# A macaron block with a selective scan: order of the replicates, and softplus's last products on GpSimd

**Profiler page.** One profiled execution on the slowest core, in us unless ns is written; L12 is line 12 of the kernel. 1 busy time (PEld: TensorE's weight loads), 2 busy tenths in 40 slices (PEclk: granted clock), 3 DMA queues, 4 the chain that ended last, 5 costly groups with the idle time before them and its releaser, 6 DMA issues. The chain is left out here.

```text
span 960.5 us, 8466 instructions
## 1 busy us (share of the span) xinstructions
PE 753.4 (78%) x2296; PEld 324.7 (34%) x2296; DVE 690.3 (72%) x1263; ACT 499.2 (52%) x924; POOL 440.1 (46%) x388
## 2 busy tenths in 40 slices
PE   0566497779879888897899887988789888778638
PEld 0232143224423343344333443344334333333212
DVE  0340387679967996789777986799678978899522
ACT  1146253746575556646664657555654656444312
POOL 0000444484546545644447444654465456656200
PEclk9988597779889988998799988998899899968958
DMA  4201400131033202330034103320233011302011
GB/s 138 99 1 55 131 0 1 56 102 30 1 122 110 55 1 100 87 101 0 1 131 129 26 1 122 110 55 1 89 106 81 1 56 49 82 1 88 12 55 44
DMA packets 32959, 58.38 MB, mean 61 GB/s; under 512 B 6064, under 2 KB 15504, under 8 KB 32912
## 3 DMA queue, kind: packets, MB, share of 16 engines
q1 hardware_dynamic: 31760, 56.15, 19.5%
q10 hardware_dynamic: 1152, 1.70, 0.5%
HBM read 38.70 MB, written 2.36 MB: 43 GB/s over the span
## 5 line engine op out<-in xcount | busy, mean ns | idle before, releaser
L1029 POOL TENSOR_TENSOR pS<-hS,Crep 128x512 f32<-128x512 f32 x256 | 325.6, 1276 | 338.0 <-DVE hS L798 337.8
L798 DVE TENSOR_TENSOR_SCAN hS<-aS,pU 128x512 f32<-128x512 f32 x256 | 309.6, 1210 | 0.0
L422 PE MATMUL pA<-stk,rep_sel 128*128 128x512 f32 x256 | 169.7, 663 | 97.5 <-ACT aS L594 97.0
L790 DVE TENSOR_TENSOR pU<-pU,Brep 128x512 f32<-128x512 f32 x256 | 176.3, 689 | 62.0 <-PE pU L431 61.9
L594 ACT ACTIVATE aS<-pA,a_neg 128x512 f32<-128x512 f32 x256 | 173.4, 677 | 34.7 <-PE pA L422 33.6
L637 ACT ACTIVATE hid<-tS 128x512 f32<-128x512 f32 x144 | 90.7, 630 | 159.2 <-DVE tS L901 158.6
L401 PE MATMUL pAcc<-hid,w2T 128*128 128x512 f32 x288 | 150.9, 606 | 1.1 <-ACT hid L637 1.0
L431 PE MATMUL pU<-stk,rep_sel 128*128 128x512 f32 x256 | 117.7, 460 | 18.0 <-DMA stk<-lo 11.7
L422 PEld LDWEIGHTS pA<-stk,rep_sel 128*128 128x128 f32 x256 | 53.4, 209 | 208.9 <-ACT aS L594 174.5
L901 DVE SCALAR_TENSOR_TENSOR tS<-bank_w,wbc 128x512 f32<-128x512 f32 x64 | 43.5, 680 | 72.4 <-PE bank_w L395 52.7
L395 PE MATMUL bank_x<-xnT_x,w1T 128*128 128x512 f32 x144 | 80.7, 643 | 5.8 <-DVE tS L901 4.4
(11 more groups left out here) (144 smaller groups left out, 817.0 us busy)
## 6 DMA issues: line engine op xcount, KB each, us to landing
wbc<-w_dram SPq DMA_DIRECT2D x64, 512.0 KB, 4.8
stk<-lo SPq DMA_DIRECT2D x64, 128.0 KB, 2.3
stk<-hi_dt SPq DMA_DIRECT2D x32, 128.0 KB, 2.3
stk<-hi_du SPq DMA_DIRECT2D x32, 128.0 KB, 2.3
x_in<-in_x SPq DMA_DIRECT2D x8, 256.0 KB, 7.0
out<-x SPq DMA_DIRECT2D x8, 256.0 KB, 2.6
hS<-in_rep_sel ACTq DMA_DIRECT2D x2, 256.0 KB, 6.9
w1T<-in_w1T ACTq DMA_DIRECT2D x2, 256.0 KB, 8.9
```

What stands on the lines that cost most here:

```text
L422: pe.matmul(pA[:], rep_sel[:, s, :], stk[0][h][:, q, :], start=True, stop=True).then_inc(dtrep_ok, 1)
L790: dve.tensor_tensor(pU[g % 3][:], pU[g % 3][:], Brep[p][:], ALU.mult).then_inc(b_ok, 1)
L798: dve.tensor_tensor_scan(hS[k % 4][:], aS[k % 4][:], pU[g % 3][:], 0.0, ALU.mult, ALU.add).then_inc(h_ok, 1)
L1029: pool.tensor_tensor(pS[k % 8][:], hS[k % 4][:], Crep[p][:], ALU.mult).then_inc(p_ok, 1)
```

**Starting point.**

| what | before |
|---|---|
| time, median of 3 runs (lowest to highest) | 966.87 us (963.7 to 969.98) |
| the profiled execution's own time | 962.25 us |
| span of that execution | 960.5 us |
| mean granted TensorE clock | 0.875 of full speed |
| TensorE matmul busy | 753.4 us (78%) |
| VectorE busy | 690.3 us (72%) |
| ScalarE busy | 499.2 us (52%) |
| GpSimd busy | 440.1 us (46%) |
| GpSimd's product with C, 128x512, x256 | 1276 ns each |

**Reference program.**

```python
x = x + 0.5 * ffn(layernorm(x))        # 8 experts, top 2 of 8 by sigmoid weights, squared relu, plus a shared expert
x = x + mamba(layernorm(x))
x = x + 0.5 * ffn(layernorm(x))

def mamba(x):                          # 256 inner channels, 16 states
    out = rmsnorm(x, norm_w)
    x_branch, z_branch = split(out @ in_proj_w.T)
    x_conv = silu(conv_b + sum(pad(x_branch)[:, k:k + L] * conv_w[:, k] for k in range(4)))
    dt_low, B, C = split(x_conv @ x_proj_w.T)
    dt = softplus(dt_low @ dt_proj_w.T + dt_proj_b)
    # step by step over the 512 tokens:  h = exp(dt * A) * h + (dt * u) * B ;  y = sum(h * C)
    y = selective_scan(x_conv, dt, -exp(A_log), B, C, D) * silu(z_branch)
    return rmsnorm(y @ out_proj_w.T + x, norm_f_w)
```

**Modification.** TensorE's replicate of dt stood at the end of a slot, three slots ahead; it now stands at the start of the next slot, behind the replicate of dt*u, two ahead. The last two of softplus's passes on VectorE become two products on GpSimd, behind one more pass of ScalarE that scales the logarithm; the steps that use dt come later by a slot or two. The convolution's second half has a bank of its own, and the z products come after it, in slot 16. Four products of the middle norm go from VectorE to GpSimd. The last sum of a finished sequence is added by VectorE one slot later, first in its side steps.

```diff
-        Y_TAP = ((14, 14, 14, 14), (15, 15, 15, 16))
-        Y_Z, Y_SILU, Y_XP = (14, 15), 17, 19
-        Y_DT, Y_EX, Y_LG, Y_TM, Y_HI = (20, 21), 21, 22, 24, 25
-        Y_DT2, Y_DTU, Y_SPLIT = (24, 24), (25, 26), (26, 27)
+        Y_TAP = ((14, 14, 14, 14), (15, 15, 15, 15))
+        Y_Z, Y_SILU, Y_XP = (16, 16), 17, 19
+        Y_DT, Y_EX, Y_LG, Y_TM, Y_HI = (20, 21), 21, 22, 24, 26
+        Y_DT2, Y_DTU, Y_SPLIT = (25, 25), (26, 27), (27, 29)
...
+        conv_bank = (bank["x"], pAcc)
...
         # TensorE, side_slot
-                                elif s == 0:
-                                    pe.wait_ge(xz_ok, m * HV + h)
-                                last = pe.matmul(bank["x"][:, s:L], tapT[:, TAPS - 1 - s, h * P:(h + 1) * P], xmT[:, 0:L - s],
+                                last = pe.matmul(conv_bank[h][:, s:L], tapT[:, TAPS - 1 - s, h * P:(h + 1) * P], xmT[:, 0:L - s],
...
-                            pe.matmul(pAcc[:], inzT[:, h * P:(h + 1) * P], xmT[:], start=True, stop=True).then_inc(zfull_ok, 1)
+                            pe.wait_ge(xz_ok, m * HV + h + 1)
+                            pe.matmul(conv_bank[h][:], inzT[:, h * P:(h + 1) * P], xmT[:], start=True, stop=True).then_inc(zfull_ok, 1)
...
         # TensorE, iteration
                     if k + 2 < NT:
                         replicate_dtu(n, k + 2)
+                        replicate_dt(n, k + 2)
                     elif more(n):
                         replicate_dtu(n + 1, k + 2 - NT)
+                        replicate_dt(n + 1, k + 2 - NT)
...
                     side_slot(k, n, p, parts)
-                    if k + A_PE < NT:
-                        replicate_dt(n, k + A_PE)
-                    elif more(n):
-                        replicate_dt(n + 1, k + A_PE - NT)
...
         # ScalarE, slot Y_LG
-                        act.activation(dt_[:], dt_[:], ACT.Square, bias=sp_b[:, 0:1], scale=SP_S).then_inc(sq2_ok, 1)
+                        act.activation(dt_[:], dt_[:], ACT.Square, bias=sp_b[:, 0:1], scale=SP_S).then_inc(spq_ok, 1)
+                        act.activation(lg[:], lg[:], ACT.Identity, bias=sp_k[:, 0:1], scale=SP_L).then_inc(sq2_ok, 1)
...
         # VectorE, side_slot (the add of the last sum moves to its head, at slot W_ADD = 2)
-                    if k == Y_NORM:
-                        dve.tensor_tensor(q_y[:], rstd["y"][:], rstd["y"][:], ALU.mult).then_inc(rsq_ok, 1)
-                        dve.tensor_tensor(q_y[:], q_y[:], var_["y"][:], ALU.mult).then_inc(qy_ok, 1)
-                    if k == Y_XM:
-                        dve.tensor_tensor(s_y[:], r_y[:], rstd["y"][:], ALU.mult).then_inc(s_ok, 1)
-                        dve.tensor_tensor(nb["y"][:], mean_["y"][:], s_y[:], ALU.mult).then_inc(nb_ok["y"], 1)
-                    if k == Y_TM:
-                        dve.scalar_tensor_tensor(dt_[:], lg[:], SP_L, dt_[:], ALU.mult, ALU.subtract).then_inc(spl_ok, 1)
-                        dve.scalar_tensor_tensor(dt_[:], dt_[:], SP_K, ab[:], ALU.add, ALU.mult).then_inc(sp_ok, 1)
...
         # GpSimd, side_slot (the norm's four products stand here too, in slots Y_LN and Y_NORM)
+                    if k == Y_TM:
+                        pool.wait_ge(spq_ok, m + 1)
+                        pool.wait_ge(sq2_ok, m + 1)
+                        pool.tensor_tensor(dt_[:], lg[:], dt_[:], ALU.subtract).then_inc(spl_ok, 1)
+                        pool.wait_ge(spl_ok, m + 1)
+                        pool.tensor_tensor(dt_[:], dt_[:], ab[:], ALU.mult).then_inc(sp_ok, 1)
```

More of the change, by code:

```diff
@@ L40 @@
 SP_S, SP_C, SP_K, SP_L = 0.036874836084725714, -1.1298120519975388, 2.276475185078262, -0.49999745917974786
-UX, UG, UW = 18, 2, 14
+UX, UG, UW = 16, 2, 14
 GR = 2 * TT
@@ L79, in build_program @@
         sp_b = sb("sp_b", [P, 1])
+        sp_k = sb("sp_k", [P, 1])
         C = ("w", "x")
@@ L189, in build_program @@
         ln_ok = sem("ln"); qy_ok = sem("qy"); lq_ok = sem("lq"); ry_ok = sem("ry"); xm_ok = sem("xm"); rsq_ok = sem("rsq")
-        xmT_ok = sem("xmT"); xz_ok = sem("xz"); zfull_ok = sem("zfull"); zc_ok = sem("zc"); silu_ok = sem("silu")
+        xmT_ok = sem("xmT"); xz_ok = sem("xz"); conv_full = [sem(f"conv_full{h}") for h in range(HV)]; zfull_ok = sem("zfull"); zc_ok = sem("zc"); silu_ok = sem("silu")
         dbl_ok = sem("dbl"); B_ok = sem("B"); C_ok = sem("C")
-        ab_ok = sem("ab"); rl_ok = sem("rl"); ex1_ok = sem("ex1"); lg_ok = sem("lg"); sq1_ok = sem("sq1"); sq2_ok = sem("sq2")
+        ab_ok = sem("ab"); rl_ok = sem("rl"); ex1_ok = sem("ex1"); lg_ok = sem("lg"); sq1_ok = sem("sq1"); sq2_ok = sem("sq2"); spq_ok = sem("spq")
         spl_ok = sem("spl"); sp_ok = sem("sp"); dt_ok = sem("dt"); dtu_ok = sem("dtu")
@@ L218, in build_program @@
         UG_T, UG_GATE = 0, 1
-        UX_MM, UX_FIN, UY_T, UY_XZ, UY_DTL, UY_DT, UY_B, UY_C = 0, 9, 10, 11, 13, 14, 16, 17
+        UX_MM, UX_FIN, UY_T, UY_DTL, UY_DT, UY_B, UY_C = 0, 9, 10, 11, 12, 14, 15
         X_FIN, X_STACK = 10, 2
@@ L227, in build_program @@
         Y_LN, Y_NORM, Y_XM, Y_T, Y_RES = 10, 11, 12, 13, 14
-        Y_TAP = ((14, 14, 14, 14), (15, 15, 15, 16))
-        Y_Z, Y_SILU, Y_XP = (14, 15), 17, 19
-        Y_DT, Y_EX, Y_LG, Y_TM, Y_HI = (20, 21), 21, 22, 24, 25
-        Y_DT2, Y_DTU, Y_SPLIT = (24, 24), (25, 26), (26, 27)
+        Y_TAP = ((14, 14, 14, 14), (15, 15, 15, 15))
+        Y_Z, Y_SILU, Y_XP = (16, 16), 17, 19
+        Y_DT, Y_EX, Y_LG, Y_TM, Y_HI = (20, 21), 21, 22, 24, 26
+        Y_DT2, Y_DTU, Y_SPLIT = (25, 25), (26, 27), (27, 29)
         Y_B, Y_C = 23, 24
         W_Y1, W_OUT, W_OT, W_R, W_MS, W_X2 = 2, 3, 4, 5, 5, 6
-        W_ST, W_NORM, W_XN, W_T, W_SWT, W_FIN = 8, 9, 10, 11, 18, 1
+        W_ST, W_NORM, W_XN, W_T, W_SWT, W_FIN, W_ADD = 8, 9, 10, 11, 18, 1, 2
         W_E = (22, 23, 24, 25, 26, 27, 28, 29, 30)
@@ L244, in build_program @@
         Y0_SLOT, SUM_LAG = 19, 5
-        A_PE, A_ACT = 3, 2
         def flat(x):
@@ L263, in schedule, with finished @@
             side(NB, 0, ("w",))
-        def finished(k, n):
-            if k == W_FIN and n >= 2:
+        def finished(k, n, slot):
+            if k == slot and n >= 2:
                 return n - 2
@@ L273, in build_program @@
         block = ctx.enter_context(nc.Block())
-        N_FIRST, N_SP, N_ACT, N_MEMSET, N_SETUP = 4, 15, 8, 2, 8
+        N_FIRST, N_SP, N_ACT, N_MEMSET, N_SETUP = 4, 15, 8, 3, 9
         @block.sync
@@ L504, in side_slot @@
                     weight_rows(parts)
-                q = finished(k, n)
+                q = finished(k, n, W_FIN)
                 if q is not None:
@@ L518, in side_slot @@
                                     pe.wait_ge(xmT_ok, m + 1)
-                                elif s == 0:
-                                    pe.wait_ge(xz_ok, m * HV + h)
-                                last = pe.matmul(bank["x"][:, s:L], tapT[:, TAPS - 1 - s, h * P:(h + 1) * P], xmT[:, 0:L - s],
+                                last = pe.matmul(conv_bank[h][:, s:L], tapT[:, TAPS - 1 - s, h * P:(h + 1) * P], xmT[:, 0:L - s],
                                                  start=(s == 0), stop=(s == TAPS - 1))
                                 if s == TAPS - 1:
-                                    last.then_inc(full["x"], 1)
+                                    last.then_inc(conv_full[h], 1)
                     for h in range(HV):
                         if k == Y_Z[h]:
[L527 to L530, removed]
-                            pe.matmul(pAcc[:], inzT[:, h * P:(h + 1) * P], xmT[:], start=True, stop=True).then_inc(zfull_ok, 1)
+                            pe.wait_ge(xz_ok, m * HV + h + 1)
+                            pe.matmul(conv_bank[h][:], inzT[:, h * P:(h + 1) * P], xmT[:], start=True, stop=True).then_inc(zfull_ok, 1)
                     if k == Y_XP:
-                        pe.wait_ge(xz_ok, m * HV + HV)
                         project((silu_ok, m + 1), [xpT[:, h, :] for h in range(HV)], [u_[1 - p][h] for h in range(HV)])
@@ L556, in iteration @@
                         replicate_dt(n, 1)
-                        replicate_dt(n, 2)
                     if k + 2 < NT:
                         replicate_dtu(n, k + 2)
+                        replicate_dt(n, k + 2)
                     elif more(n):
                         replicate_dtu(n + 1, k + 2 - NT)
+                        replicate_dt(n + 1, k + 2 - NT)
                     if k == SUM_LAG - CG and n > 0:
@@ L700, in side_slot @@
                         if k == Y_TAP[h][TAPS - 1]:
-                            act.wait_ge(full["x"], use_x(m, UY_XZ + h) + 1)
-                            act.activation(xz[:, h, :], bank["x"][:], ACT.Identity, bias=conv_b[:, h:h + 1]).then_inc(xz_ok, 1)
+                            act.wait_ge(conv_full[h], m + 1)
+                            act.activation(xz[:, h, :], conv_bank[h][:], ACT.Identity, bias=conv_b[:, h:h + 1]).then_inc(xz_ok, 1)
                     for h in range(HV):
@@ L705, in side_slot @@
```

(39 more changed lines are left out.)

**Outcome.** The changed kernel takes 997.07 us (median of 4 runs, 990.18 to 999.73) against 967.12 us beside it; the ratio is 1.03, 95% interval 1.0238 to 1.0362. It is 3% slower.

The account below looks back on a forecast made before the run. VectorE, or a ring through ScalarE and TensorE, was taken to bound most of an iteration. Gains of 2.3 + 1 + 1.5 + 0.5 us, 5.3 us, over seven iterations made 37 us, 27 us surviving: 940 us, range 920 to 963.

Parts of the forecast that it names:

- 2.3 us an iteration from the norm's products, which leave VectorE: Middle norm: two tiny products of 1.14 us each leave VectorE in a stretch without gaps, so all 2.3 us count.
- 1 us gained at softplus: Softplus: two passes leave VectorE, GpSimd's added time lies mostly where it idled, ScalarE's dtu wait shortens; net 1 us an iteration.
- way to the other side: Iteration's end: GpSimd's chain and late replicate stack make TensorE stand about 5 us, seven times; 977 us; slower by over 1% 0.08.
- 1.5 us an iteration because TensorE fills its wait at pA with the other replicate: Second half: dtu replicate ahead partly fills TensorE's pA wait, VectorE's replicate wait shrinks; convolution bank and later z help; 1.5 us.
- 0.5 us from the earlier-read last sum: Last sum of a finished sequence: reading it earlier was to gain 0.5 us an iteration.
- Three quarters survive the hand-overs: Whole kernel: of 37 us summed over seven iterations, three quarters were expected to survive the hand-overs, given as 27 us.

**Why the prediction was wrong.**

It forecast 940 us, 27 us faster; the kernel became 30 us slower. The main cause of the outcome is TensorE's clock. The two longest of TensorE's waits in an iteration of the changed kernel are 2.74 us, until ScalarE is through with silu and empties the bank pA, and 3.43 us, until the replicates' operands have been stacked by DMA, and behind both the granted clock stands at half. In iterations 2 to 5 it stayed at 0.50 for 16.28 us behind the first wait, where the kernel before was back at full speed about 6 us behind a wait of 3.61 us. The number that shows it: with unread products put into just these two waits and nothing else changed, the time went from 997.07 to 966.93 us, a ratio of 0.9997 to the kernel before, and the mean granted clock from 0.833 to 0.886.

Point by point (an iteration is 32 slots, one scan each):

- **"2.3 us an iteration from the norm's products, which leave VectorE": right in place, lost in the whole.** Slots 10 to 14 went from 14.0 to 11.9 us. But with the replicates' order and softplus put back and the norm's products left on GpSimd, iterations 2 to 5 took 102.4 us, against 102.5 or 102.6 us in three of the four before.
- **"1 us gained at softplus": wrong in sign.** GpSimd's passes took 2.36 and 2.37 us, near the price that was set (5.1 us together), and ScalarE's 2.44 us wait for dtu did go. But the chain through GpSimd ends in the stack for the next sequence, and this was weighed only as the way to the other side. TensorE stood 3.43 us for it. With the replicates' order put back the kernel took 968.67 us, and with softplus put back to VectorE as well 956.61 us: softplus on GpSimd cost 12 us by itself, where 7 us had been forecast as a gain. None of them lie in iterations 2 to 5, which took about 102.4 us either way; by the profiled executions 2.4 us lie ahead of the first scan and 8.9 us in iterations 0, 1 and 6. That lead-in, where nothing hides the chain, was left out of the forecast. In the changed kernel the first scan started 6.6 us later than before; the passes themselves (two of 2.34 us and one of 1.13 us in place of two of 1.23 us) are 3.4 us longer there. The 3.6 us of GpSimd's idle time set against the passes came out near by luck: dividing 58.3 us by the 16 instructions gives it, but there are eight waits, one of 33.36 us in the lead-in and six of about 3.75 us.
- **"1.5 us an iteration because TensorE fills its wait at pA with the other replicate": the step that failed most.** The wait at pA did shrink, from 97.0 to 47.8 us, but VectorE's wait for replicates, which was to shrink with it, rose from 61.9 to 122.5 us. The sum took each matmul's price as fixed. At 1.2 GHz the same matmuls cost nearly twice as much (two of the experts' products 1.91 us against 1.02), and slots 19 to 24 went from 17.8 to 21.4 us. With softplus put back, the new order made no difference that can be told (957.98 us with it, 956.61 without); it is the order together with the late stack that loses, 40 us for both against 12 us and about 1 us for each. The convolution's second bank and the later z products, counted into the same 1.5 us, brought nothing: with these alone put back the kernel took 998.22 us, and with them 997.07.
- **"0.5 us from the earlier-read last sum": not seen.** Slots 0 to 10 grew from 31.1 to 32.4 us, since the clock fell in slots 7 and 8 too: together they took 8.11 us against 6.72 before (iteration 3). With both waits filled, slots 0 to 10 took 30.75 us in the same iteration, in which the clock stayed at 1.00 there.
- **"The strongest way to the other side, a wait of about 5 us for the stack, 977 us": the right place, but the wrong mechanism and too small a loss.** The wait was 3.43 us, and what it cost beyond itself was the clock behind it. When the wait was kept and TensorE was fed during it and during the wait at silu, the loss went.
- **"Three quarters survive the hand-overs".** (Three quarters of 37 us are 28 us and not 27; nothing hangs on it.) The iterations did not move by the sum of their parts. Iterations 2 to 5 took 109.2 or 109.3 us in the changed kernel, 105.8 or 105.9 us with the wait at silu filled, and about 102.4 us with the order put back, whether softplus was back too or not; with both waits filled they took 99.9 to 104.0 us. Before, three of the four took 102.5 or 102.6 us, although VectorE then had more to do.

Still open is what decides whether the clock comes back early or late behind the same wait. In the changed kernel itself slots 19 to 24 took 16.3 us in iteration 1 and 21.4 us in iterations 2 to 5, with the same instructions in the same order behind the same wait of 2.74 us; with the order put back the clock stayed at 1.00 behind a 3.16 us wait for the stack. So the length of the wait alone does not decide it. When the wait falls may, but no run moved the time of a wait alone. It is open for the same reason why the changed kernel, and not the one with the old order, meets the long stretch at half clock.

**What to carry to other kernels.**

When TensorE shares the pace with other engines, price its matmuls by the granted clock of the stretch, and ask of every reordering what it does to TensorE's idle times and to the work behind them. A cheap test for this is to put unread products into a wait: if the kernel gets faster with more work and the granted clock of the stretch rises with it, it is the clock, and the next question is how to have useful work there. Undo the parts of a bundle one by one and also together: here 28 and 39 us came back for a loss of 30 us, so the parts cost more in company than each by itself.

**What the runs showed of the hardware.**

The half clock can outlast the wait ahead of it by far: behind 2.74 us of idle time the changed kernel has 16.28 us at 0.50, with TensorE busy for 16.26 us of them. The Trainium skill, page "TensorE: Matmul & The Clock Gate", section "Part 1: The HAM clock gate", has activity release the throttle. In this stretch TensorE was busy by the records and the clock stayed low, so the measurement limits the rule; in iteration 1 of the changed kernel the same products did bring the clock back, in slot 21 (0.91).

A product of four columns cost VectorE 1.14 us on average, but GpSimd 0.20 us. In the kernel before, the two slow ones of iteration 3 began at 451.78 and 454.88 us and lasted 1.28 us each; GpSimd's 128x512 products began at 451.77 and 454.87 us and lasted 1.27 us each. VectorE thus stood for the length of GpSimd's instruction, and did so in all seven iterations. The Trainium skill, page "SBUF — State Buffer", section "SBUF: two separate sides", says that the two share a port pair as an exclusive lock: whichever starts first, GpSimd's instruction or a VectorE instruction with two inputs in SBUF, has it for its whole length. The trace agrees, 1.28 against 1.27 us. Not every instruction of GpSimd has this effect here: in the lead-in the same two products took 0.16 and 0.23 us while GpSimd ran 128x128 instructions with a single tensor as input (0.44 us each). The gain from moving these products, which met the 1.27 us instruction in each iteration, was thus the removal of a wait and not of work.
